# A pairwise-interaction tower: product halves added by one transfer per round of four jobs, sums issued round by round

## The edit

- After each round of four jobs whose number i within the quarter is not 2 modulo 3, one accumulating DMA of two slots (1 MB) replaces two of one slot. The slots of a round are laid out lower, lower, upper, upper, so both sides are contiguous.
- The first quarter has none before its seventh group; the last two rounds of the last quarter have none either. In the last quarter seven rounds of the kind i modulo 3 = 2 are added by two GpSimd instructions instead.
- A batch of sums ends with each four-job round, and its sums are issued 13 jobs after its last job, not 10.
- `prod` has 22 slots (20), the weights 3 chunks (4), the gathered rows 7 pairs (8).
- In the first quarter the first 14 pairs' gathers stand ahead of everything; in later quarters a pair's eight gathers are spread over ten jobs. Transposes and tower layers move by a few jobs.

```diff
-W_SLOTS = 4
-NAT_SLOTS = 8
+W_SLOTS = 3
+NAT_SLOTS = 7
...
-PROD_SLOTS = 20
+PROD_SLOTS = 22
...
-Z_LAG = 10
-FOLD_SEMS = 12
+Z_LAG = 13
+FOLD_SEMS = 8
...
-        if n == len(ROUNDS) or n - first == 2 or PLACES[n][0] != PLACES[first][0]:
+        if n == len(ROUNDS) or ROUNDS[n - 1][1] == 4 or PLACES[n][0] != PLACES[first][0]:
...
-UPPER = [n for n in range(JOBS) if JOB_LIST[n][0] == "unit" and JOB_LIST[n][3] == 1]
-FOLD_NUMBER = {n: i for i, n in enumerate(n for i, n in enumerate(UPPER) if i // 2 % 3)}
-FOLDS = len(FOLD_NUMBER)
+def added_by(t, n):
+    r = ROUND_END.get(n)
+    if r is None:
+        return None
+    i = [m for m in range(len(ROUNDS)) if ROUNDS[m][1] == 4].index(r)
+    if t == 0 and n < START[6] or t == QUARTERS - 1 and n >= JOBS - 10:
+        return None
+    if i % 3 == 2:
+        return "pool" if t == QUARTERS - 1 and n > START[7] else None
+    return "dma"
...
+def place_products():
+    slot, before, last, pos = {}, {}, {}, 0
+    for t in range(QUARTERS):
+        for first, jobs, _ in ROUNDS:
+            if pos + jobs > PROD_SLOTS:
+                pos = 0
+            for k in range(jobs):
+                j = t * JOBS + first + k
+                slot[j] = pos + ((0, 2, 1, 3)[k] if jobs == 4 else k)
+                before[j] = last.get(slot[j])
+                last[slot[j]] = j
+            pos += jobs
+    return slot, before
...
-        return 0 if p < NAT_SLOTS else 2 + 8 * (p - NAT_SLOTS) + n
-    return t * JOBS + (9 * p - 100 if p < 8 else 8 * p - 74) + n
+        return 0 if p < 2 * NAT_SLOTS else START[6] - 16 + 8 * (p - 2 * NAT_SLOTS) + n
+    return t * JOBS - 84 + 10 * p + 10 * n // 8 + (1 if p == NAT_SLOTS else 0)
...
-                if n in FOLD_NUMBER:
+                if j in FOLD_DMA or j in FOLD_POOL:
                     pool.wait_ge(prod_ready, j + 1)
-                    nc.gpsimd.dma_start(prod[:, (j - 1) % PROD_SLOTS, :, :], prod[:, j % PROD_SLOTS, :, :],
-                                        accum_op=ALU.add).then_inc(folded[(t * FOLDS + FOLD_NUMBER[n]) % FOLD_SEMS], DMA)
+                    low, high = PROD_SLOT[j - 3], PROD_SLOT[j - 2]
+                if j in FOLD_DMA:
+                    nc.gpsimd.dma_start(prod[:, low:low + 2, :, :], prod[:, high:high + 2, :, :], accum_op=ALU.add
+                                        ).then_inc(folded[FOLD_DMA[j] % FOLD_SEMS], DMA)
+                elif j in FOLD_POOL:
+                    for k in range(2):
+                        add = nc.gpsimd.tensor_tensor(prod[:, low + k, :, :], prod[:, low + k, :, :],
+                                                      prod[:, high + k, :, :], ALU.add)
+                    add.then_inc(pool_folded, 1)
...
-                    halves = 2 if unit and job + 1 not in FOLD_NUMBER else 1
+                    halves = 2 if unit and added_by(t, job + 3) is None else 1
```

More of the change, by code:

```diff
@@ L113, in z_rows @@
     return rows
-UPPER = [n for n in range(JOBS) if JOB_LIST[n][0] == "unit" and JOB_LIST[n][3] == 1]
-FOLD_NUMBER = {n: i for i, n in enumerate(n for i, n in enumerate(UPPER) if i // 2 % 3)}
-FOLDS = len(FOLD_NUMBER)
+def added_by(t, n):
[8 more added lines that the diff above has]
+    return "dma"
+ROUND_END = {first + 3: r for r, (first, jobs, _) in enumerate(ROUNDS) if jobs == 4}
+FOLD_DMA, FOLD_POOL = {}, {}
+for _j in range(END):
+    _who = added_by(*divmod(_j, JOBS))
+    if _who == "dma":
+        FOLD_DMA[_j] = len(FOLD_DMA)
+    elif _who == "pool":
+        FOLD_POOL[_j] = len(FOLD_POOL)
+def place_products():
[11 more added lines that the diff above has]
+    return slot, before
+PROD_SLOT, PROD_BEFORE = place_products()
 def pair_position(t, p):
@@ L127, in pair_position @@
         return START[G] if G < 3 else START[G] - 6 + 3 * h
-    return t * JOBS + ((-14, -10, -9, -5, 0, 3, 7, 11)[p] if p < 8 else START[G] - 12 + 4 * h)
+    if p < 10:
+        return t * JOBS + (-14, -10, -9, -5, 0, 3, 7, 11, 23, 24)[p]
+    return t * JOBS + START[G] - 12 + 4 * h
 def gather_position(t, p, n):
     if t == 0:
-        return 0 if p < NAT_SLOTS else 2 + 8 * (p - NAT_SLOTS) + n
-    return t * JOBS + (9 * p - 100 if p < 8 else 8 * p - 74) + n
+        return 0 if p < 2 * NAT_SLOTS else START[6] - 16 + 8 * (p - 2 * NAT_SLOTS) + n
+    return t * JOBS - 84 + 10 * p + 10 * n // 8 + (1 if p == NAT_SLOTS else 0)
 def h1_position(t, m, part):
-    return (t + 1) * JOBS + (12, 16, 21, 25)[m] + 2 * part
+    return (t + 1) * JOBS + (13, 19, 25, 31)[m] + 3 * part
 def h2_position(t, m):
-    return (t + 1) * JOBS + 40 + 6 * m
+    return (t + 1) * JOBS + 44 + 5 * m
 def y_position(t):
-    return (t + 1) * JOBS + 52
+    return (t + 1) * JOBS + 56
 def build(nc, tables, ids, w_chunks, w1, b1, w2, b2, w3, dense_t, identity, ones_two, ones_four, out):
@@ L199, in build @@
         folded = [sem(f"folded_{s}") for s in range(FOLD_SEMS)]
+        pool_folded = sem("pool_folded")
         summed = sem("summed")
@@ L407, in _ @@
         def _(dve):
+            sums_done = 0
             for j in range(END):
                 t, n = divmod(j, JOBS)
[L410 to L414, removed]
+                if PROD_BEFORE[j] is not None:
+                    at, m = divmod(PROD_BEFORE[j], JOBS)
+                    if at * NB + BATCH_OF[m] + 1 > sums_done:
+                        sums_done = at * NB + BATCH_OF[m] + 1
+                        dve.wait_ge(summed, sums_done)
                 kind, p, g, half = JOB_LIST[n]
@@ L419, in _ @@
                 dve.wait_ge(u_ready, j + 1)
-                slot = j % PROD_SLOTS
+                slot = PROD_SLOT[j]
                 if kind == "unit":
@@ L474, in sum_batch @@
                 pe.wait_ge(prod_ready, t * JOBS + end)
[L475 to L478, removed]
+                for j in range(t * JOBS + first, t * JOBS + end):
+                    if j in FOLD_DMA:
+                        pe.wait_ge(folded[FOLD_DMA[j] % FOLD_SEMS], (FOLD_DMA[j] // FOLD_SEMS + 1) * DMA)
+                    elif j in FOLD_POOL:
+                        pe.wait_ge(pool_folded, FOLD_POOL[j] + 1)
                 z_block = PLACES[lo][0]
@@ L491, in sum_batch @@
                             mm = nc.tensor.matmul(z_ps[32 * a:32 * a + 32, :], pattern,
-                                                  prod[:, (t * JOBS + n) % PROD_SLOTS, a % 2, :],
+                                                  prod[:, PROD_SLOT[t * JOBS + n], a % 2, :],
                                                   start=(half == 0 and opens(r, a)),
```

## The computation

```python
e = jnp.stack([tbl_0[ids[:, 0]], ..., tbl_39[ids[:, 39]]], axis=1)
p, q = e[:, rowidx], e[:, colidx]                      # 780 pairs, row < col
z = jnp.einsum('bie,fie,bif->bi', p, param, q)
h = jnp.concatenate([z, dense_ctx], axis=1)            # 780 + 16
h = jnp.maximum(h @ W_top1 + b_top1, 0.0)              # 512
h = jnp.maximum(h @ W_top2 + b_top2, 0.0)              # 256
y = h @ W_top3
```

## Where the time went without the edit

| | before |
|---|---|
| median time | 1371.77 us (1371.07 to 1373.52, 3 runs) |
| profiled execution: time, span | 1371.62 us, 1369.8 us |
| TensorE matmul (PE) busy | 1249.1 us, 91% of the span |
| VectorE (DVE) busy | 928.8 us, 68% |
| GpSimd (POOL) busy | 861.5 us, 63% |
| granted TensorE clock, mean | 0.971 of full |
| DMA moved | 222.11 MB, mean 162 GB/s |
| chain that ended last | PE 47%, POOL 34%, issue 9%, DVE 5%, DMA 4% |

### Its profile

One profiled execution on the slowest core, in us unless ns is written; L12 is line 12 of the kernel. 1 busy time (PEld: TensorE's weight loads), 2 busy tenths in 40 slices (PEclk: granted clock), 3 DMA queues, 4 the chain that ended last, 5 costly groups with the idle time before them and its releaser, 6 DMA issues.

```text
span 1369.8 us, 15067 instructions
## 1 busy us (share of the span) xinstructions
PE 1249.1 (91%) x5984; PEld 430.8 (31%) x5984; DVE 928.8 (68%) x840; ACT 84.6 (6%) x137; POOL 861.5 (63%) x884
## 2 busy tenths in 40 slices
PE   1469889999999998999999999999999999999989
PEld 0223223323333332323333333333233333333323
DVE  0246767877854687888774677887784567888860
ACT  0000000000100000000010000000010010000001
POOL 6777888888473776688474778588666478412110
PEclk9589989999999999999999999999999999999999
DMA  3258878988974778798884777988896578888760
GB/s 91 61 163 178 180 168 185 197 183 165 213 179 88 163 173 187 171 198 184 175 191 91 160 164 175 193 193 182 182 218 134 110 152 190 186 193 174 171 123 0
DMA packets 93549, 222.11 MB, mean 162 GB/s; under 512 B 22116, under 2 KB 22500, under 8 KB 93352
## 3 DMA queue, kind: packets, MB, share of 16 engines
q0 software_dynamic: 55040, 146.86, 57.7%
q1 hardware_dynamic: 38304, 74.15, 16.7%
q10 hardware_dynamic: 136, 0.14, 0.0%
HBM read 76.35 MB, written 0.01 MB: 56 GB/s over the span
## 4 chain that ended last, share of the span: by engine, by line
PE 47%; POOL 34%; issue 9%; DVE 5%; DMA 4%; ACT 0%; POOLq 0%
POOL nat L316 26%; PE u L466 23%; PE z_ps L491 11%; POOL prod L330 8%; PE x_ps L502 6%; DMA prod<-prod 4%; DVE prod L422 4%; PE x_ps L445 2%; PE u L502 2%; PE x_ps L508 2%; PE u L461 1%; DVE prod L427 1%; PE u L559 1%; PE u L468 0%; DVE prod L433 0%
## 5 line engine op out<-in xcount | busy, mean ns | idle before, releaser
L422 DVE TENSOR_TENSOR prod<-u,emb_t 128x1024 f32<-128x1024 f32 x720 | 831.4, 1216 | 340.2 <-PE u L468 339.1
L466 PE MATMUL u<-q_sb,w_sb 64*128 64x512 f32 x1520 | 763.4, 623 | 7.0 <-issue 1.7
L468 PE MATMUL u<-q_sb,w_sb 64*128 64x512 f32 x1520 | 764.4, 624 | 0.0
L316 POOL DMA_INDIRECT nat<-in_tbl,ids_sb x640 | 630.0, 984 | 196.7 <-issue 193.7
L330 POOL DMA_DIRECT2D prod<-prod x240 | 235.3, 988 | 265.6 <-DVE prod L422 249.4
L466 PEld LDWEIGHTS u<-q_sb,w_sb 64*128 64x128 f32 x1520 | 253.3, 188 | 465.5 <-issue 242.4
L491 PE MATMUL z_ps<-prod,four 128*32 128x512 f32 x1920 | 259.4, 627 | 44.9 <-DMA prod<-prod 35.5
L468 PEld LDWEIGHTS u<-q_sb,w_sb 64*128 64x128 f32 x1520 | 252.6, 188 | 0.0
L491 PEld LDWEIGHTS z_ps<-prod,four 128*32 128x32 f32 x1920 | 60.1, 112 | 207.2 <-issue 140.4
L445 PE MATMUL x_ps<-ident,nat 128*128 128x128 f32 x320 | 55.7, 299 | 55.4 <-DMA nat<-in_tbl,ids_sb 55.4
L345 ACT ACTIVATE q_sb<-x_ps 128x512 f32<-128x512 f32 x80 | 47.9, 599 | 756.1 <-PE x_ps L445 745.5
(11 more groups left out here) (23 smaller groups left out, 116.5 us busy)
## 6 DMA issues: line engine op xcount, KB each, us to landing
prod<-prod POOLq DMA_DIRECT2D x240, 512.0 KB, 5.8
w_sb<-in_w_chunks SPq DMA_DIRECT2D x160, 320.0 KB
emb_t<-q_sb SPq DMA_DIRECT2D x288, 64.0 KB
nat<-in_tbl,ids_sb POOLq DMA_INDIRECT x640
w_sb<-in_w SPq DMA_DIRECT2D x1, 1792.0 KB, 7.9
w_sb<-in_w SPq DMA_DIRECT2D x1, 512.0 KB, 8.6
ids_sb<-in_ids SPq DMA_DIRECT2D x1, 240.0 KB, 6.6
z_t<-in_dense_t ACTq DMA_DIRECT2D x4, 32.0 KB, 3.5
```

The source lines that it names most:

```text
L316: nc.gpsimd.indirect_dma_start(out=nat[:, g % NAT_SLOTS, b, f, :], out_offset=None, in_=tables[2 * p + f], in_offset=bass.IndirectOffsetOn ...
L422: nc.vector.tensor_tensor(prod[:, slot, :, :], u[:, j % U_SLOTS, :, :], emb_t[:, g, half:half + 1, :].to_broadcast([P, 2, QB]), ALU.mult). ...
L466: nc.tensor.matmul(u[:, j % U_SLOTS, 0, :], w[0:E, :], q_sb[0:E, q_slot(t, p), :], start=True, stop=True)
L468: nc.tensor.matmul(u[:, j % U_SLOTS, 1, :], w[E:P, :], q_sb[E:P, q_slot(t, p), :], start=True, stop=True).then_inc(u_ready, 1)
```

## Expected

TensorE, busy 1249.1 of 1369.8 us, was taken to set the end. From 1371.8 us: minus 54 of waits, plus 10 for batches, 3 for halves and 5 for late transfers gave 1336 us, between 1317 and 1358.

## Timing with the edit

Faster: a run takes 6.6% less time than it did.

| | before | after |
|---|---|---|
| median time | 1371.77 us | 1281.45 us (1281.14 to 1282.34, 4 runs) |
| ratio, to the median of four runs of the kernel before (1372.36 us) | | 0.9339, 95% interval 0.9323 to 0.9355 |
| span of the profiled execution | 1369.8 us | 1279.4 us |
| TensorE busy | 1249.1 us (91%) | 1213.6 us (95%) |
| TensorE idle (span minus busy) | 120.7 us | 65.8 us |

The span fell by 90.4 us: 54.9 us of idle time and 35.5 us of busy time of TensorE. The forecast had 49 us less waiting and 13 us *more* work.

The account below looks back on a forecast made before the run.

Parts of the forecast that it names:

- the added work: TensorE's sums: 76 more batches at 0.13 us, 10 us, and four more halves at 0.86 us, 3 us.
- The waits: TensorE's waits for accumulating transfers (46.8 us) and some 7 of 9.4 us for products go: minus 54 us.
- late transfers: Some accumulating transfers still land late for TensorE's sums: say 5 us of waits remain.
- the gathers' waits at the start: TensorE's 55.4 us of gather waits, before the first quarter's fourth group, stay: the first pairs' gathers already run alone.
- The batches: Batches of sums on TensorE go from 28 to 47 a quarter, each costing 0.13 us beside its halves: 10 us more.
- GpSimd's fewer issues: On GpSimd's stream, 240 transfer issues of 988 ns become 109, freeing some 129 us, 20 between the first quarter's gathers.
- the three jobs of lag: Sums on TensorE come three jobs later, about 4.7 us, beside a 5.8 us landing for half the size.
- The strongest way to the other side: 1 MB transfers land in twice the time, hold gathers behind them, keep 46.8 us of waits: 1385 us; slower given 0.08.

## Looking back

### Why the kernel became faster, and why the forecast was too small

**Main cause.** TensorE no longer waits for the accumulating transfers, and it no longer runs at half clock after such waits. Of 90.4 us that the span lost, 54.9 are idle time of TensorE (waits for transfers fell from 46.8 to 1.3 us, for products from 9.4 to 1.5). Another 16.8, by estimate, are half of the 33.6 us that TensorE was busy at 1.2 instead of 2.4 GHz in or right behind those waits. A like difference of 3.6 us lies in the first 98 us, where both kernels wait for gathers (9.8 us lost against 6.2); five variants of the changed kernel with the same first gathers lost 5.4 to 8.7 us there, so it need not come from the change. The remaining 15.1, found by subtraction, are put down to the shorter runs of jobs, net of the added work; a run below supports that size. The forecast was 1336 us, in a range of 1317 to 1358; the time is 1281.45.

**The waits: right in size.** The forecast took off 54 us of waits and left 5 for late transfers, 49 in all; idle time fell by 54.9. It also held that the gathers' waits at the start stay (55.4 us before, 56.8 after), and that an issue of 1 MB costs GpSimd what one of 512 KB does (971 and 988 ns).

**The clock: missed.** The forecast valued a wait at its own length. With 20 waits put into the changed kernel, 56.1 us in all or 2.8 us each, it took 88.1 us longer: 16 stretches at half clock, 61.4 us together, followed them. A wait there cost 1.57 times its length. In the kernel before, half clock behind its waits cost some 16.8 us on top of them, hidden in the busy time. The Trainium skill, "TensorE: Matmul & The Clock Gate", section "Terms", puts the penalty at about the throttled time times one minus the granted share; the trace agrees, with 30.7 us by that rule against 88.1 - 56.1 = 32.0 measured.

**The batches: wrong sign.** The forecast charged 10 us for 76 more batches at 0.13 us and 3 us for four more halves to sum. It took the busy share of 91% for work. A part of it was TensorE held by VectorE, which takes 1.16 to 1.22 us for a job: in long runs of jobs (up to eight) between sums the fifth to seventh job took 1.14 to 1.22 us, where second jobs took 0.89. The profile models when a matmul ends, so such a wait shows at the load of the next weights and not as idle time: these loads waited 199.9 us for VectorE before and 146.3 after, partly under running matmuls. After sums were issued round by round, 29 of the jobs that ran at the full clock after 100 us stood at the fifth or sixth place of a run, where 133 had. With two-round batches back and ten jobs of lag, the kernel took 1312.9 us against 1296.0 with that lag alone, and TensorE was busy 19.6 us longer (some 6.0 of it half clock) at nearly the same idle time; so one-round batches gain some 14 us net. This is close to the 15.1 us net that subtraction leaves, which would be 28 for the pace if the 13 us of added work are right. With 13 jobs of lag two-round batches cost 32.7 us, but there VectorE also waited 40.6 us for product slots.

**The sum, term by term.** Forecast: -54 + 5 + 13 = -36. Measured or estimated: -54.9 (idle time), -16.8 - 3.6 (clock, missing in the forecast), -15.1 (batches and work, forecast +13) = -90.4. The two failed terms are worth 48.5 us of the 54.4 by which the forecast was off, the waits 5.9.

**What removed the waits: no single part.** The forecast gave their end to GpSimd's fewer issues and the three jobs of lag. Undone one at a time in the changed kernel: two transfers to a round +4.5 us, transfers and gathers of the first quarter as before +2.8, ten jobs of lag +14.5; the three together +37.0; with two-round batches as well +49.3; with the places of gathers, transposes and tower layers and the slot counts too +75.5, and only then did the waits for transfers come back to 49.2 us. The spread places, which the forecast didn't count, are the largest step of this order (26.2 us), though VectorE's waits for slots (22.1 us) are in it. So it was in part luck that the forecast had the size of the waits right: no run shows that fewer issues and the lag alone remove them. The order of undoing matters, so these are no shares, and each is a difference of single executions. The Trainium skill, "DMA: Bandwidth & Descriptors", section "Rules for kernel authors", advises to issue a transfer early and wait for it late; the lag's 14.5 us agree.

**The strongest way to the other side did not come.** It was that transfers of 1 MB land in twice the time and keep the waits. They landed in 8.4 us instead of 5.8, 1.45 times as long, and 1.3 us of waits were left.

**Open.** The last 15 us between the kernel with all of this undone (1357.0) and the kernel before were not taken apart. Eight of the nine experiments are single executions; seven executions of the kernel before lay between 1367.0 and 1379.6 us, so steps of some 12 us between kernels with many waits are not certain.

### What to carry to other kernels

A busy share of 91% is no bound on what can be gained: look under it for stretches at half clock behind waits, and for waits at the weight loads, which don't show as idle time of the matmuls. Where a fast engine feeds a slower one through a few slots and has other work too, interleave that work in small pieces: here the sums after every four jobs, not eight. When several parts of a change each give slack to the same stream, undoing one shows little; undo them together.

### What the runs showed of the hardware

- Waits of TensorE were often followed by a stretch at 1.2 GHz (granted clock 0.50). After the first 98 us of the kernel before, ten of 14 waits of over 2 us had one in them or right behind them; four of 2.05 to 2.58 us had none, nor had six of 1.28 to 1.72. In the run with 20 waits put in (2.8 us in the mean) 16 had one. So the length of a wait alone did not decide it.
- An accumulating transfer of 1 MB costs GpSimd no more to issue than one of 512 KB (971 and 988 ns). It landed in 8.4 us, 1.45 times the 5.8 of the kernel before; but the changed kernel with two transfers of 512 KB, back to back, had 7.5 us for each, so the size is not all that sets the time to landing.
- A GpSimd add of 128 x 1024 floats took 2.36 us (14 of them, in the mean), where VectorE's product of that size took 1.22.
